# Attention layer: other slots for the block transposes, value loads in quarters, LayerNorm one slot later

## The chip, the cores and the metric

The kernel runs on one core of a Trainium2 chip. The metric is the device time of one execution in microseconds; the median of several executions counts.

## The reference

Four layers over 4096 nodes with 256 features. Each is `x = layernorm(x + layer(x, adj))`. The change is in layer 0 alone, a masked multi-head attention (4 heads of 64):

```
q, k, v = split(x @ Wqkv + bqkv)                    # per head: 4096 x 64
scores  = q k^T * 64**-0.5 + graph_bias * adj       # 4096 x 4096 per head
scores  = where(adj == 0, -1e9, scores)
out     = softmax(scores) @ v                       # heads side by side
x1      = layernorm(x + out @ Wout + bout)
```

Layers 1 to 3 need `adj` with nodes on the other axis as well; layer 0 therefore also writes a transposed copy, `adjT`, to memory on the side.

## The kernel before

Layer 0 first makes keys and values for all nodes (the first 100 us). It then walks over 16 **chunks** of 256 query rows. A chunk has 4 heads, a head has 8 **beats** (a beat is a 128 x 1024 piece of scores), and four beats make a **side**: 8 sides in a chunk, sides 2h and 2h+1 for head h. Within a side the **slot** r runs from 0 to 3; (side, r) names a slot. The work is software pipelined and each engine runs its own program in order:

- **TensorE** (`tensor_program`): per side four score pieces S0 to S3 (L580, four matmuls each), for a head ahead by 12 beats, and four groups of transposes T0 to T3 of earlier probabilities (L593), in the order S0 T0 S1 T1 T2 S2 T3 S3; then in every side one small projection or q matmul or neither, and two quarters of `aggregate` (L606, 32 matmuls, probabilities times values). Three PSUM places are used in turn, so S0 needs the score reads up to slot 2 of the side before, S1 those up to slot 3, T1 needs the read of S0, and S2 the read of S1.
- **VectorE** (`vector_program`): in each slot it reads one score piece (L866: adds the bias, keeps the maximum), and then does what the tables give to that slot: bias pieces of the next chunk (`MAKE_BIAS`, sides 4 to 6, L817 with a mask from GpSimd, L828 and L830 alone), `start_acc`, `add_step`, `finish_q`, the LayerNorm of the chunk before, and `turn_block`: an in-place transpose (L886) of one 128 x 512 block of `adj` in 32 x 32 squares.
- **ScalarE** (`scalar_program`): exponentials (L717), copies of the transposed probabilities to SBUF (L726), and it issues the loads of the next head's values (L766).
- **GpSimd** (`gpsimd_program`): masks from newly loaded bias pieces (L503), the power of the LayerNorm (L129) and the store of the chunk's result (L495).
- **SyncE** (`sync_program`) issues the other transfers in one fixed order: at the start of each slot the store of every block that was turned in the slot before (four DMAs each, L404, after waiting for the transpose), then the load of the block three further on (L394), after waiting for the store that frees its place; then, in sides 3 and 4, one bias piece of the next chunk (L383, after the last read of the old piece), and twice in a chunk a load of x rows (L471, L474).

There are four places for blocks and the load runs three blocks ahead of the transpose. The table `BLOCKS_AT` says how many blocks are turned in which slot; it holds 17 blocks for a chunk, 256 in all:

```
def store_block(b):      # L396: waits block_turned >= b + 1, then 4 DMAs
def store_turned(c, side, r):
    for b in blocks_in(c, side, r):
        store_block(b)
        if b + 3 < BLOCKS:
            wait(sync, block_stored[(b + 3) % BLOCK_PLACES], ...)   # store of b - 1
            load_block(b + 3)
```

Of the kernel before, what the change touches and what calls it, by code (L numbers as in the profile page):

```python
# [26 lines left out]
H = 4  # L27
HD = D // H
NT = N // P
# [119 lines left out]
def layer0_attention(nc, shared, x, adj, Wqkv, bqkv, Wout, bout, graph_bias, v_heads, value_stored, x1, x1_stored, adjT):  # L149
# [20 lines left out]
    AHEAD = 12  # L170
    EXP_AHEAD = 5
    TWINS = BEATS // 2
    HALF_TILES = NT // 2
    PT_SLOTS = 4
    BIAS_LOAD = 12
    HALF = PIECE // 2
# [22 lines left out]
    SCORE_STEP = (0, 2, 5, 7)  # L199
    TURN_STEP = (1, 3, 4, 6)  # L200
    SIDE_STEPS = 2 * SIDE
    BLOCKS_AT = {(0, 0): 1, (0, 2): 1, (1, 0): 1, (1, 2): 1, (2, 1): 1, (2, 2): 1, (2, 3): 1, (3, 0): 1, (3, 1): 1, (3, 2): 1, (4, 0): 1, (4, 2): 1, (5, 0): 1, (6, 3): 1, (7, 0): 1, (7, 1): 1, (7, 2): 1}
    CHUNK_BLOCKS = sum(BLOCKS_AT.values())
    WIDE = (3, 6)
    NARROW = tuple(i for i in range(BEATS) if i not in WIDE)
    x_tiles, adj_tiles, x1_tiles, w_rows = tiles_of(x), tiles_of(adj), tiles_of(x1), tiles_of(Wqkv)
    with ExitStack() as ctx:
        sp = Space(nc, ctx, "at")
# [4 lines left out]
        q = sp.sb("q", [P, 3, 2, CN], F32R)  # L213
# [5 lines left out]
        values = sp.sb("values", [P, TWINS, NT // TWINS, HD])  # L219
        pT = sp.sb("pT", [P, PT_SLOTS, GROUP * CN])  # L220
        acc = sp.sb("acc", [P, CT, D])
# [10 lines left out]
        ln = LayerNorm(sp, CT)  # L232
# [51 lines left out]
        inv_ready = sp.sem("inv_ready")  # L284
        turned = sp.sem("turned")
        pT_ready = sp.sem("pT_ready")
        value_loaded = [sp.sem(f"value_loaded{q}") for q in range(2)]
        aggregated = sp.sem("aggregated")
        oT_ready = sp.sem("oT_ready")
        projected = sp.sem("projected")  # L290
# [1 line left out]
        acc_ready = sp.sem("acc_ready")  # L292
# [82 lines left out]

        def sync_program(sync, early):
            def load_values(h, q):
                sync.dma_start(values[:, 2 * q:2 * q + 2, :, :], v_heads[h][:, q * HALF_TILES:(q + 1) * HALF_TILES, :])\
                    .then_inc(value_loaded[q], 16)

            def load_bias(c, i):
                t, pp = piece_at(i)
# [53 lines left out]
            for u in range(RUN_PLACES, RUNS):  # L436
                load_run(u)
                load_bias(0, u)
            for q in range(2):
                for k in range(2):  # L440
                    sync.wait_ge(value_stored[k], 16 * H * 2 * (q + 1))
                load_values(0, q)

            sync.wait_ge(run_turned, RUNS)
# [11 lines left out]
            def body(c, last):  # L456
                for h, half, side, j0 in sides():
                    for r in range(SIDE):
                        at = BEATS * h + j0 + r
                        if r:  # L460
                            store_turned(c, side, r - 1)
                        elif side:
                            store_turned(c, side - 1, SIDE - 1)
                        elif c:
                            store_turned(c - 1, SIDES - 1, SIDE - 1)
                        if last:
                            early(sync, at)
                            continue
                        if h == 1 and half == 0 and r == 1:
                            sync.wait_ge(acc_start, CT * (c + 1))  # L470
                            sync.dma_start(xs[:], x_tiles[:, bass.ds((c + 1) * CT, CT), :]).then_inc(x_loaded, 16)  # L471
                        if h == H - 1 and half == 1 and r == 1:
                            wait(sync, wide_used, len(WIDE) * (c + 1))
                            sync.dma_start(xs[:], x_tiles[:, bass.ds((c + 1) * CT, CT), :]).then_inc(x_loaded, 16)  # L474
                        if BIAS_LOAD <= at < BIAS_LOAD + BEATS:
                            i = at - BIAS_LOAD
                            sync.wait_ge(score_read, CHUNK_BEATS * c + (H - 1) * BEATS + i + 1)
                            load_bias(c + 1, i)
            chunks(sync, body)

        def gpsimd_program(pool):
# [32 lines left out]
        def tensor_program(pe, early):  # L514
# [82 lines left out]
            def aggregate(c, h, q):  # L597

                s = H * c + h
                if q == 0:  # L600
                    wait(pe, oT_ready, s)
                pe.wait_ge(value_loaded[q // 2], 16 * (s + 1))
                pe.wait_ge(pT_ready, BEATS * s + 2 * (q + 1))
                for a in range(2 * GROUP):
                    side, slot = a % 2, (2 * q + a // GROUP) % PT_SLOTS
                    last = pe.matmul(o_bank[side * HD:(side + 1) * HD, 0:CN], values[:, q, a, :],  # L606
                                     pT[:, slot, a % GROUP * CN:(a % GROUP + 1) * CN], start=q == 0 and a < 2,
                                     stop=q == TWINS - 1 and a >= 2 * GROUP - 2)
                last.then_inc(aggregated, 1)
# [71 lines left out]
        def scalar_program(act):  # L681
# [68 lines left out]
            def body(c, last):  # L750
                for h, half, side, j0 in sides():
                    s = H * c + h
                    has_before = not is_first(c, h)
                    G = SIDES * c + side

                    def exps(r):
                        j = j0 + r + EXP_AHEAD
                        if not (last and h + j // BEATS >= H):
                            exponentials(*unit_after(c, h, j // BEATS), j % BEATS)

                    if half == 0 and has_before:
                        keep_oT(s - 1)
                    if has_before if half == 0 else not (last and h == H - 1):
                        q = 1 - half
                        act.wait_ge(aggregated, TWINS * (s + half - 1) + 2 * (q + 1))
                        act.dma_start(values[:, 2 * q:2 * q + 2, :, :],  # L766
                                      v_heads[(h + half) % H][:, q * HALF_TILES:(q + 1) * HALF_TILES, :])\
                           .then_inc(value_loaded[q], 16)
                    keep_pT(s, j0, turn_place(G, 0), is_first(c, h))
                    exps(0)  # L770
                    keep_pT(s, j0 + 1, turn_place(G, 1), is_first(c, h))
                    if half == 1 and h == 1 and not last:
                        keep_xT(c + 1)
                    keep_pT(s, j0 + 2, turn_place(G, 2), False)
                    keep_pT(s, j0 + 3, turn_place(G, 3), False)
                    if half == 1 and h % 2 and not (last and h + 3 >= H):
                        keep_q(*unit_after(c, h, 3))
                    for r in range(1, SIDE):
                        exps(r)
# [3 lines left out]
        def vector_program(dve, early):  # L783
# [104 lines left out]
            def start_acc(c):  # L888

                wait(dve, x1_stored, 16 * c)  # L890
                dve.wait_ge(x_loaded, x_loads(c, False))
                for t in range(CT):
                    dve.tensor_tensor(acc[:, t, :], xs[:, t, :], bo[:], ALU.add).then_inc(acc_start, 1)
# [38 lines left out]
            def body(c, last):  # L932
                for h, half, side, j0 in sides():
                    s = H * c + h
                    before = unit_after(c, h, -1)
                    has_before = not is_first(c, h)
                    G = SIDES * c + side
                    for r in range(SIDE):
                        j = j0 + r + AHEAD
                        if not (last and h + j // BEATS >= H):  # L940
                            read_scores(*unit_after(c, h, j // BEATS), j % BEATS, score_place(G, r))
                        if r == 1:
                            if half == 1:
                                invert_sums(s, h % 2)
                            if side == 1 and c:
                                ln.normalise(dve, acc, c - 1)
                        if r == 0 and side == 2:
                            start_acc(c)
                        if r == 3:
                            if half == 0 and has_before:  # L950
                                add_step(s - 1, before[1], before[1] % 2, before[0])
                            if side == 0 and c:
                                dve.wait_ge(acc_ready, s)
                                ln.statistics(dve, acc, c - 1)
                            if half == 1 and h % 2 and not (last and h + 3 >= H):
                                for e in range(2):
                                    finish_q(*unit_after(c, h, 3), e)
                        if (side, r) in MAKE_BIAS and not last:
                            i = MAKE_BIAS[side, r]
                            if i in WIDE:  # L960
                                make_wide_bias(c + 1, i)
                            else:
                                make_bias(c + 1, i)
                        for b in blocks_in(c, side, r):
                            turn_block(b)
                        if last:
                            early(dve, SIDE * side + r)
# [1057 lines left out]
```

## Time and profile before

| what | value |
|---|---|
| median of 3 runs | 3053.57 us (3050.59 to 3062.02) |
| profiled execution, time | 3062.02 us |
| profiled execution, span | 3060.1 us |
| busy: TensorE, VectorE, ScalarE, GpSimd | 2959.7, 2104.1, 1885.9, 756.0 us |
| TensorE clock granted, mean | 0.993 |
| bytes moved | 534.41 MB, 175 GB/s over the span |

The profiled execution is one of the three runs. Its own time is 1.9 us over its span, and 8.4 us over the median. An engine's busy time is the sum of its instructions' durations; SyncE only issues and waits. In the timelines a bracket gives the idle time before a group and what ended it.

### The profile page before, as it was taken

To read this page: it belongs to the slowest core of one execution; us is meant where nothing else is said; L and a number is where in the kernel's file an instruction comes from. 1 tells how busy PE (TensorE), PEld (TensorE's weight loads), DVE (VectorE), ACT (ScalarE), POOL (GpSimd) and SP (SyncE) were. 2 spreads that over 40 slices of the span, in tenths; PEclk is the share of its full clock that TensorE was granted. 3 is DMA by queue.
4 is the path that set the end of the run, shared out by engine and by line. 5 is a ranking of instruction groups with operands and counts; after the bars stand their busy time and mean duration, and the time that the engine had idled before them with its cause. 6 is when DMAs were issued, how large, how long until landed. Compare 5 with 4: busy or idle time off the path is not lost.

```text
span 3060.1 us, 45164 instructions
## 1 busy us (share of the span) xinstructions
PE 2959.7 (97%) x16612; PEld 2186.8 (71%) x16612; DVE 2104.1 (69%) x3607; ACT 1885.9 (62%) x2705; POOL 756.0 (25%) x454
## 2 busy tenths in 40 slices
PE   8999999999999999999998899999999999999998
PEld 5677777777777777777776555555558888788887
DVE  6677777777777777777766977777636545565464
ACT  4677777777777777777775677777653333433332
POOL 2123311333113321233210355555501001000000
PEclk9999999999999999999999999999999999999999
DMA  5699998899989998999947243333079988989882
GB/s 184 137 181 193 186 191 175 187 192 207 169 186 190 187 205 178 179 192 195 197 100 278 88 145 137 124 138 138 21 178 212 217 199 201 218 204 218 203 196 59
DMA packets 707435, 534.41 MB, mean 175 GB/s; under 512 B 563728, under 2 KB 603920, under 8 KB 690832
## 3 DMA queue, kind: packets, MB, share of 16 engines
q1 hardware_dynamic: 682176, 445.00, 65.1%
q10 hardware_dynamic: 18144, 66.07, 8.0%
q0 software_dynamic: 6896, 20.45, 2.3%
q8 instruction: 133, 2.18, 0.3%
q14 instruction: 86, 0.70, 0.1%
HBM read 443.29 MB, written 88.08 MB: 174 GB/s over the span
## 4 chain that ended last, share of the span: by engine, by line
PE 68%; DMA 11%; DVE 7%; issue 5%; SPq 4%; POOL 3%; ACT 2%; POOLq 0%; DVEq 0%; ACTq 0%
PE gl_four L1475 12%; PE at_o L606 9%; PE gl_quad L1528 7%; PE gl_quad L1529 7%; PE gl_quad L1530 7%; PE at_turn L580 6%; PE at_turn L593 5%; DMA adjT<-at_probs 4%; PE at_score L580 3%; PE gl_quad L1458 3%; DMA at_probs<-in_adj 3%; PE at_score L593 3%; SPq L404 3%; DMA at_bias<-in_adj 2%; POOL at_masked L503 2%
## 5 line engine op out<-in xcount | busy, mean ns | idle before, releaser
L717 ACT ACTIVATE at_probs<-at_probs,at_minus_max 128x1024 f32<-128x1024 f32 x512 | 581.6, 1139 | 9.6 <-DVE at_minus_max L871 8.7
L866 DVE CUSTOM_DVE_ANT_0 at_probs<-at_turn,at_bias 128x1024 f32<-128x1024 f32 x336 | 407.1, 1212 | 172.4 <-PE at_turn L580 167.3
L503 POOL TENSOR_SCALAR at_masked<-at_bias 128x512 bf16<-128x512 f32 x180 | 365.6, 2043 | 630.9 <-DMA at_bias<-in_adj 624.7
L726 ACT ACTIVATE at_pT<-at_turn 128x1024 f32<-128x1024 f32 x342 | 346.0, 1024 | 252.2 <-PE at_turn L593 251.9
L606 PE MATMUL at_o<-at_pT,at_values 128*64 128x256 f32 x4096 | 470.3, 382 | 0.0
L1475 PE MATMUL gl_four<-gl_early,gl_first_wh 128*128 128x512 f32 x1024 | 460.8, 593 | 6.0 <-ACT gl_early L1596 6.0
L1621 ACT ACTIVATE gl_split<-gl_units 128x1024 fp32r<-128x1024 f32 x256 | 263.7, 1055 | 278.6 <-PE gl_quad L1530 278.6
L580 PE MATMUL at_turn<-at_kT,at_q 128*128 128x512 f32 x1344 | 397.7, 418 | 22.6 <-DVE at_maxima L866 22.6
L1528 PE MATMUL gl_quad<-gl_split,gl_rows_hi 128*128 128x512 f32 x1024 | 403.0, 394 | 6.0 <-DVE gl_split L1809 6.0
L606 PEld LDWEIGHTS at_o<-at_pT,at_values 128*64 128x64 f32 x4096 | 282.5, 137 | 172.8 <-issue 43.2
L1529 PE MATMUL gl_quad<-gl_split,gl_rows_hi 128*128 128x512 f32 x1024 | 399.2, 390 | 0.0
L1530 PE MATMUL gl_quad<-gl_split,gl_rows_lo 128*128 128x512 f32 x1024 | 399.0, 390 | 0.0
L1809 DVE TENSOR_TENSOR gl_split<-gl_units,gl_split 128x1024 fp32r<-128x1024 f32 x256 | 306.2, 1222 | 116.3 <-ACT gl_split L1621 115.9
L593 PE MATMUL at_turn<-all_ident,at_probs 128*128 128x128 f32 x2736 | 351.2, 274 | 7.1 <-DVE at_maxima L866 4.5
L593 PEld LDWEIGHTS at_turn<-all_ident,at_probs 128*128 128x128 f32 x2736 | 315.4, 141 | 47.4 <-DVE at_maxima L866 11.5
L1475 PEld LDWEIGHTS gl_four<-gl_early,gl_first_wh 128*128 128x128 f32 x1024 | 184.6, 190 | 190.8 <-issue 184.1
L1171 POOL TENSOR_SCALAR gl_first_weights<-gl_first_weights 128x1024 f32<-128x1024 f32 x57 | 237.3, 4163 | 267.4 <-ACT gl_first_weights L1578 267.4
L580 PEld LDWEIGHTS at_turn<-at_kT,at_q 128*128 128x128 f32 x1344 | 228.7, 190 | 87.8 <-issue 29.1
L866 DVE CUSTOM_DVE_ANT_0 at_probs<-at_score,at_bias 128x1024 f32<-128x1024 f32 x176 | 213.3, 1212 | 89.7 <-PE at_score L580 87.2
L726 ACT ACTIVATE at_pT<-at_score 128x1024 f32<-128x1024 f32 x170 | 174.0, 1024 | 125.2 <-PE at_score L593 125.2
L886 DVE STREAM_TRANSPOSE at_probs<-at_probs 128x512 f32<-128x512 f32 x256 | 180.4, 705 | 73.6 <-DMA at_probs<-in_adj 73.4
L1596 ACT ACTIVATE gl_early<-gl_quad 128x1024 f32<-128x1024 f32 x128 | 130.9, 1023 | 155.8 <-PE gl_quad L1458 155.8
(135 smaller groups left out, 3880.6 us busy)
## 6 DMA issues: line engine op xcount, KB each, us to landing
gl_units<-adjT SPq DMA_DIRECT2D x512, 256.0 KB, 7.9
at_bias<-in_adj SPq DMA_DIRECT2D x128, 512.0 KB, 6.1
at_probs<-in_adj SPq DMA_DIRECT2D x256, 256.0 KB, 5.4
adjT<-at_probs SPq DMA_DIRECT2D x1024, 64.0 KB, 4.9
gl_first_weights<-in_adj SPq DMA_DIRECT2D x32, 2048.0 KB, 8.2
at_values<-v_heads ACTq DMA_DIRECT2D x126, 512.0 KB, 5.6
gl_early<-x SPq DMA_DIRECT2D x160, 128.0 KB, 2.7
x<-gl_early POOLq DMA_DIRECT2D x64, 128.0 KB, 2.7
```

The source lines that it names most:

```text
L503: pool.tensor_scalar(masked[:, g % MASKS, :], part, 0.0, MASKED / SCALE, ALU.is_equal, ALU.mult)\
L580: last = pe.matmul(place[:, at], q[:, q_place(h), part, t * P:(t + 1) * P], kT[:, h, col:col + BANK], start=part == 0, stop=part == 1)
L593: last = pe.transpose(place[:, a * CN + t * P:a * CN + (t + 1) * P], ring[:, place_in_ring(s, m // BEATS), t, m % BEATS * P:(m % BEATS + 1 ...
L606: last = pe.matmul(o_bank[side * HD:(side + 1) * HD, 0:CN], values[:, q, a, :], pT[:, slot, a % GROUP * CN:(a % GROUP + 1) * CN], start=q ...
L717: act.activation(part, part, ACT.Exp, bias=minus_max[:, k, t:t + 1], scale=1.0, accum_out=sums[:, k, t, pp:pp + 1]).then_inc(prob_ready, 1)
L726: act.activation(pT[:, j % PT_SLOTS, :], place[:], ACT.Copy).then_inc(pT_ready, 1)
L866: dve.tensor_tensor_reduce(out=ring[:, place_in_ring(u, pp), t, :], in0=place[:], in1=bias[:, t, at], scale=SCALE, scalar=LOWEST, op0=ALU. ...
L1475: last = pe.matmul(out_bank1[c % 2][half], wh[:, m * D + half * P:m * D + (half + 1) * P], pT[:, g % PT_RING, part * CN:(part + 1) * CN], ...
L1528: pe.matmul(out_bank3[r % 2][half], rows_hi[:, at], block_hi, start=first, stop=False)
L1529: pe.matmul(out_bank3[r % 2][half], rows_hi[:, at], block_lo, start=False, stop=False)
L1530: last = pe.matmul(out_bank3[r % 2][half], rows_lo[:, at], block_hi, start=False, stop=final)
L1809: dve.tensor_tensor(split3[:, slot, 1, :], tiles[:, n, part:part + 2 * CN], split3[:, slot, 0, :].bitcast(F32), ALU.subtract).then_inc(lo3 ...
```

## The change

Four edits, all in `layer0_attention`:

1. `BLOCKS_AT`: the same 17 blocks of a chunk lie in other slots. By side, before: 2, 2, 3, 3, 2, 1, 1, 3; after: 3, 3, 3, 2, 0, 0, 2, 4. After, all are in slots 1 and 3, with up to three in one slot.
2. The values of the next head are loaded in four DMAs of 256 KB in place of two of 512 KB, each with its own semaphore and issued once its own quarter has been aggregated.
3. The LayerNorm statistics of the chunk before go from (0, 3) to (1, 1), its normalisation from (1, 1) to (1, 3).
4. `start_acc` goes from (2, 0) to (2, 1), and the load of x rows that waits for it from the second to the third slot of side 2.

```diff
-    BLOCKS_AT = {(0, 0): 1, (0, 2): 1, (1, 0): 1, (1, 2): 1, (2, 1): 1, (2, 2): 1, (2, 3): 1, (3, 0): 1, (3, 1): 1, (3, 2): 1, (4, 0): 1, (4, 2): 1, (5, 0): 1, (6, 3): 1, (7, 0): 1, (7, 1): 1, (7, 2): 1}
+    BLOCKS_AT = {(0, 1): 1, (0, 3): 2, (1, 3): 3, (2, 1): 1, (2, 3): 2, (3, 1): 1, (3, 3): 1, (6, 3): 2, (7, 1): 1, (7, 3): 3}
...
-        value_loaded = [sp.sem(f"value_loaded{q}") for q in range(2)]
+        value_loaded = [sp.sem(f"value_loaded{q}") for q in range(TWINS)]
...
             def load_values(h, q):
-                sync.dma_start(values[:, 2 * q:2 * q + 2, :, :], v_heads[h][:, q * HALF_TILES:(q + 1) * HALF_TILES, :])\
-                    .then_inc(value_loaded[q], 16)
+                at = slice(q * (NT // TWINS), (q + 1) * (NT // TWINS))
+                sync.dma_start(values[:, q, :, :], v_heads[h][:, at, :]).then_inc(value_loaded[q], 16)
...
-            for q in range(2):
+            for q in range(TWINS):
                 for k in range(2):
-                    sync.wait_ge(value_stored[k], 16 * H * 2 * (q + 1))
+                    sync.wait_ge(value_stored[k], 16 * H * (q + 1))
                 load_values(0, q)
...
-                        if h == 1 and half == 0 and r == 1:
+                        if h == 1 and half == 0 and r == 2:
                             sync.wait_ge(acc_start, CT * (c + 1))
...
-                pe.wait_ge(value_loaded[q // 2], 16 * (s + 1))
+                pe.wait_ge(value_loaded[q], 16 * (s + 1))
...
-                    if has_before if half == 0 else not (last and h == H - 1):
-                        q = 1 - half
-                        act.wait_ge(aggregated, TWINS * (s + half - 1) + 2 * (q + 1))
-                        act.dma_start(values[:, 2 * q:2 * q + 2, :, :],
-                                      v_heads[(h + half) % H][:, q * HALF_TILES:(q + 1) * HALF_TILES, :])\
-                           .then_inc(value_loaded[q], 16)
+                    for q in (2, 3) if half == 0 else (0, 1):
+                        if has_before if half == 0 else not (last and h == H - 1):
+                            act.wait_ge(aggregated, TWINS * (s + half - 1) + q + 1)
+                            at_q = slice(q * (NT // TWINS), (q + 1) * (NT // TWINS))
+                            act.dma_start(values[:, q, :, :], v_heads[(h + half) % H][:, at_q, :])\
+                               .then_inc(value_loaded[q], 16)
...
-                            if side == 1 and c:
-                                ln.normalise(dve, acc, c - 1)
-                        if r == 0 and side == 2:
-                            start_acc(c)
+                            if side == 1 and has_before and c:
+                                dve.wait_ge(acc_ready, s)
+                                ln.statistics(dve, acc, c - 1)
+                            if side == 2:
+                                start_acc(c)
                         if r == 3:
...
-                            if side == 0 and c:
-                                dve.wait_ge(acc_ready, s)
-                                ln.statistics(dve, acc, c - 1)
+                            if side == 1 and c:
+                                ln.normalise(dve, acc, c - 1)
```

## Rows read from the trace of the kernel before

**Rows 1.** TensorE's waits in 122 to 1600 us: total us, times, longest.

```profile
PE at_turn L580 <- DVE at_maxima L866: 22.0, 13, 3.9
PE at_score L580 <- DVE at_maxima L866: 10.7, 6, 2.8
PE at_turn L593 <- DVE at_maxima L866: 3.2, 5, 1.6
PE at_score L593 <- DVE at_maxima L866: 1.5, 2, 1.3
```

**Rows 2.** Stretches: length, busy us (instructions) by engine, clock, DMA share, GB/s.

```profile
122.00:1600.00 1478.00, 1440.30 (x10155) 1112.34 (x10155) 1114.10 (x2091) 1085.11 (x1596) 388.32 (x210) 1.00 0.90 184
756.00:769.80 13.80, 12.42 (x88) 9.27 (x86) 11.77 (x20) 8.39 (x12) 6.65 (x4) 1.00 0.65 155
```

**Rows 3.** VectorE's timeline: two `start_acc` of successive chunks, both in slot (2, 0).

```profile
709.58 0.75 DVE L893 TENSOR_TENSOR at_acc<-at_xs,at_bo 128x256 f32<-128x256 f32 x2
...
805.51 0.76 DVE L893 TENSOR_TENSOR at_acc<-at_xs,at_bo 128x256 f32<-128x256 f32 x2
```

**Rows 4.** VectorE's waits in 122 to 1600 us for blocks and for masks.

```profile
DVE at_probs L886 <- DMA at_probs<-in_adj: 73.4, 51, 3.1
DVE at_bias L817 <- POOL at_masked L503: 34.0, 50, 2.1
```

**Rows 5.** TensorE's timeline: S2 of side 6, then S0 and T1 of side 0.

```profile
760.61 1.20 PE L580 MATMUL at_score<-at_kT,at_q 128*128 128x512 f32 x4 [1.38 <-DVE at_maxima L866]
...
780.15 1.19 PE L580 MATMUL at_turn<-at_kT,at_q 128*128 128x512 f32 x4
...
782.99 1.03 PE L593 MATMUL at_turn<-all_ident,at_probs 128*128 128x128 f32 x8
```

**Rows 6.** VectorE's timeline: slots (3, 0), (6, 0), (7, 2), and (0, 0) twice.

```profile
720.32 1.23 DVE L866 CUSTOM_DVE_ANT_0 at_probs<-at_turn,at_bias 128x1024 f32<-128x1024 f32 x1 [2.62 <-PE at_turn L580]
...
758.53 0.75 DVE L817 SCALAR_TENSOR_TENSOR at_bias<-at_bias,at_gain,at_masked 128x512 f32<-128x512 f32 x1 [0.66 <-POOL at_masked L503]
...
777.15 0.71 DVE L886 STREAM_TRANSPOSE at_probs<-at_probs 128x512 f32<-128x512 f32 x1 [1.82 <-DMA at_probs<-in_adj]
...
781.50 1.23 DVE L866 CUSTOM_DVE_ANT_0 at_probs<-at_turn,at_bias 128x1024 f32<-128x1024 f32 x1 [0.60 <-PE at_turn L580]
782.64 0.09 DVE L866 DVE_READ_ACCUMULATOR2_ANT at_maxima<- 128x1 f32 x1
```

**Rows 7.** SyncE's timeline, its DMA issues: the last bias load, then blocks from (6, 3).

```profile
756.25 0.72 SPq L383 DMA_DIRECT2D at_bias<-in_adj  x1
...
769.86 2.36 SPq L404 DMA_DIRECT2D adjT<-at_probs  x4
772.26 0.52 SPq L394 DMA_DIRECT2D at_probs<-in_adj  x1
772.83 2.19 SPq L404 DMA_DIRECT2D adjT<-at_probs  x4
...
780.37 1.56 SPq L394 DMA_DIRECT2D at_probs<-in_adj  x1
...
789.85 3.30 SPq L404 DMA_DIRECT2D adjT<-at_probs  x4
```

**Rows 8.** DMA, 122 to 1483 us: queues (packets, MB, share), issues (KB, us to landing).

```profile
q1 hardware_dynamic: 560716, 190.99, 74.4%
q10 hardware_dynamic: 16183, 58.95, 16.2%
...
at_probs<-in_adj SPq DMA_DIRECT2D x238, 256.0 KB, 5.4
at_values<-v_heads ACTq DMA_DIRECT2D x112, 512.0 KB, 5.7
```

**Rows 9.** ScalarE's timeline at the start of side 2: a value load, then the next copy.

```profile
707.22 0.33 ACTq L766 DMA_DIRECT2D at_values<-v_heads  x1
709.20 1.03 ACT L726 ACTIVATE at_pT<-at_score 128x1024 f32<-128x1024 f32 x1 [1.61 <-PE at_score L593]
```

More of the change, by code:

```diff
@@ L172, in layer0_attention @@
     TWINS = BEATS // 2
-    HALF_TILES = NT // 2
     PT_SLOTS = 4
```

## The prediction

> **What bounds the kernel now.** I read the stretch of the 16 chunks first, since nothing else is edited. TensorE is busy for 1440.3 of 1478 us there at full clock [rows 2], so it sets the pace. Next come its waits [rows 1]: all four lines of any size name VectorE's score read L866, 22.0 + 10.7 + 3.2 + 1.5 = 37.4 us. One chunk lasts 805.51 - 709.58 = 95.93 us [rows 3], so the stretch is 15.4 chunks and TensorE waits 2.4 us in each. Nothing of TensorE waits for values. What can be won is at most those 2.4 us a chunk; what can be lost is open.
>
> Why are the reads late? VectorE's own waits [rows 4] name two suppliers, masks from GpSimd (34.0 us) and blocks from DMA (73.4 us). The TensorE wait of the chunk I followed (1.38 us, [rows 5]) is in side 6, just after VectorE had waited 0.66 us for a mask [rows 6]. Sides 5 and 6 are where VectorE makes the bias and is nearly full: 11.77 us of work in a stretch of 13.80 [rows 2]. The masks are late since the bias loads stand in SyncE's queue behind block stores and block loads: the last one is issued at 756.25 [rows 7], in the middle of the masks' use. The waits for blocks mostly fall where VectorE has time in hand, so most of the 73.4 us costs nothing.
>
> The last view is the DMA's. The 16 engines have a share of 0.90 over the whole stretch at only 184 GB/s [rows 2], and one hole, side 6 with 0.65. So blocks are limited by packets, not bytes.
>
> **The parts, in us per chunk.**
>
> *Blocks out of sides 4 and 5: a gain.* Three transposes of 0.71 [rows 6] leave the crowded sides, and SyncE has no block to store or await between the last bias loads, so masks are ready before they are wanted. With the 0.66 wait and the 0.71 block at (5, 0) gone, nearly all of the 1.38 wait goes; I leave 0.5 of the 2.4 in each chunk. Gain 1.9; its bounds are 0 (masks still late) and 2.4.
>
> *Blocks in bunches: a loss.* Number the blocks from (6, 3): the new table turns #1 and #2 at (6, 3), #3 at (7, 1), #4 to #6 at (7, 3), #7 at (0, 1), #8 and #9 at (0, 3), #10 to #12 at (1, 3), #13 at (2, 1), #14 and #15 at (2, 3). #1 to #3 lie ready; #(n+3) is loaded only behind the store of #n. In the old trace SyncE needs from the first store at 769.86 to the sixth at 789.85 for five blocks: a cadence of 4.0 us a block, 2.97 for the first (769.86 to 772.83, engines idle before) and 4.25 for the four others. The load after a store is issued 2.4 us after it began (772.26), and lands 5.4 us after issue [rows 7, 8]. The old table already had #6's load at 780.37, 10.5 us after the first store, but turned that block a side later.
>
> Now the deadlines, on the same clock. The read of slot (0, 0) began at 781.50 and ended at 782.73 at most, its accumulator being read from 782.64; T1, which needs it, began at 782.99: 0.35 us to spare [rows 5, 6]. TensorE comes 0.9 earlier (1.38 less the 0.5 left). So #6 has to be turned by 781.50 - 0.9 + 0.35 = 780.95. Store #1 starts at 768.2: 769.86 less about 1.7 of mask waits and block work (34.0 / 15.4 = 2.2 of mask waits is the most). With cadence c the load of #(n+3) is issued at 768.2 + (n - 1)c + 2.4, and the block is turned 5.4 + 0.71 later:
>
> - #6 (n = 3): 776.7 + 2c, late by 2c - 4.2.
> - #15 (n = 12): 776.7 + 11c, due before the read of (3, 0), 720.32 + 95.93 - 0.9 + 0.35 = 815.7 [rows 3, 6]; late by 11c - 39.0, in which the lateness at #6 is contained.
>
> The greater of the two is TensorE's new wait. For c I have two readings. The seen one is 4.0. The other is packet time: the SP queue took 74.4% of 1361 us = 1013 us, from which I take 112 bias loads (8 a chunk, the size of a value load) at a value load's 16.2% x 1361 / 112 = 1.97 us, and 28 loads of x at half of it: 765 us for 238 blocks, 3.2 us each [rows 8]. The values' 16.2% leaves 0.84 of the engines: 3.8 us. I take 3.9: #6 late by 3.6, #15 by 3.9. Loss 3.9. Bounds of c: 3.2 (engines for blocks alone) gives 2.2, 4.25 gives 7.8.
>
> Waiting itself inside slots 1 to 3 is cheap, for the next read due is S0's of the next side. That is why I price only the bunches before (0, 0) and (3, 0). Behind a late block stand, on VectorE, the next read, and on SyncE all later stores and the bias loads; the first two bias loads come after #15's queue, about 2 to 3 us later than now, the others earlier.
>
> *Value loads in quarters.* Eight more issues of 0.33 us a chunk on ScalarE, one in each side, each ahead of a copy before which it now idles 1.61 us [rows 9]: nothing; were that cover gone, 8 x 0.33 = 2.6 a chunk. The last wait (two quarters aggregated in the side before, or all four) is the old one. The packets become half as long, 128 more per load. A block is 4 x 512 + 128 packets in 3.2 us of 16 engines, 0.024 us a packet, so 128 more cost at most 128 x 0.024 / 16 = 0.19 us a load, 1.5 a chunk of DMA time; I take 0. The Trainium skill ("DMA: Bandwidth & Descriptors", Specifications) puts the least size for line rate at 512 B, by which pieces of 2 KB cost nothing extra; by the row's bound the cadence would grow by some 2%. No run yet shows which.
>
> *LayerNorm, `start_acc`, the x rows.* The same instructions, moved to slots 1 and 3, which have time in hand: nothing. Two queues they are moved past: GpSimd issues the result's store two slots later, and `start_acc` waits for it; SyncE's x load is now behind #13's store and the load of #16, and TensorE's transposes of x in side 3 wait for it. Both were hidden by most of a side; if SyncE is late by a block (4.0), the second may show, so it counts in the upper range, 0 to 2.
>
> **Sum.** -1.9 + 3.9 = +2.0 a chunk. The pattern occurs 15 times (the last chunk turns one block): +30 us. On the profiled 3062.0 that is 3092; on the median, 8.4 below it, 3084.
>
> **Rivals.**
>
> - *The blocks arrive in time, faster.* Break-even is a loss of 1.9, 2c - 4.2 = 1.9, c about 3.1, close to the 2.97 of the first block on idle engines. Below 2.1 no wait is left and the change is -1.9 x 15 = -28: 3025. For it: the bunches come where no bias load runs. Against it: sustained 4.25 there. The Trainium skill (same page, Specifications) gives a fabric ceiling of 435 GB/s; by it 0.5 MB of a block takes 1.2 us and this rival holds. The share of 0.90 at 184 GB/s disagrees.
> - *The waits trade places.* c from 3.1 to 3.4: between no change and +0.7 a chunk, under 11 us: about 3058.
> - *The queue falls behind.* c = 4.25, the x load late and the masks no earlier: 7.8 - 1.9 = 5.9 a chunk, +88: 3142. The mean share of 0.90 speaks for it, with sides 4 and 5 now leaving the engines idle and the same transfers squeezed into the rest; against it, lateness itself gives the queue time.
>
> **How the numbers follow.** The forecast (3065 to 3115 is its own range, c from 3.4 to 4.1) gets 0.46, the falling-behind rival 0.13, the trade 0.17, the faster one 0.24. Less than 0.5%, 15 us, is about what this kernel's measurement can't tell from no change. Slower 0.59, same 0.17, faster 0.24. The range 3020 to 3130 holds the faster rival and cuts the far end of the slow one.
>
> **What would show it.** VectorE's waits for masks near 0 and TensorE's waits in sides 5 and 6 gone. VectorE's waits for blocks well above 73.4 us, with the longest above 3.1, sitting at (7, 3) and (2, 3), each followed by a TensorE wait at T1 or S1. A chunk of about 98 us. A DMA share near 0.5 in sides 5 and 6. I am wrong if the block waits stay inside slot 3's idle time, which would show as SyncE's cadence at 3 us, or if x rows or values appear among TensorE's waits.

## The result, and the profile after

The kernel after takes 3180.93 us (median of four runs, 3180.02 to 3185.33; a fifth, of 6838.51 us, is left out as disturbed) against 3054.12 before: a ratio of 1.0414, 95% interval 1.0386 to 1.0443. Slower was forecast, but 30 us of it, not 127, and the time lies outside the range. The profiled execution took 3181.8 us. Line numbers after are one lower than before.

TensorE's waits after, from 122 us to the end of the 16 chunks (total us, times, longest), answer to [rows 1]:

```profile
PE at_turn L592 <- DVE at_maxima L865: 52.4, 23, 4.6
PE at_mixed L550 <- DMA at_xs<-in_x: 28.6, 14, 4.1
PE at_score L592 <- DVE at_maxima L865: 26.2, 12, 4.1
PE at_turn L579 <- DVE at_maxima L865: 9.4, 10, 1.0
PE at_score L579 <- DVE at_maxima L865: 5.5, 5, 1.7
```

The 32.7 us of waits in the score matmuls (30.3 of them at S2 of side 6) are down to 14.9. Two kinds have grown or are new: 78.6 us at T1 (the transposes L592, after a late read of slot 0), against 4.7 before, and 28.6 us for rows of x. The sum is 122.1 against 37.4.

The same stretch, up to the same matmul as in [rows 2], and four pieces of it (length; busy us and instructions of PE, weight loads, DVE, ACT, POOL; clock; DMA share; GB/s), answer to [rows 2]:

```profile
122.00:1722.20 1600.20, 1478.08 (x10155) 1138.62 (x10155) 1123.55 (x2089) 1092.26 (x1596) 396.93 (x210) 0.97 0.82 170
834.00:838.00 4.00, 1.49 (x7) 1.49 (x8) 3.09 (x5) 0.72 (x2) 0.00 (x0) 0.78 1.14 213
836.30:839.50 3.20, 2.99 (x14) 2.99 (x15) 1.51 (x5) 0.99 (x1) 0.00 (x0) 0.50 1.07 157
773.30:777.00 3.70, 3.68 (x27) 3.40 (x28) 1.11 (x1) 1.97 (x3) 0.00 (x0) 1.00 1.03 155
806.00:818.00 12.00, 10.34 (x77) 8.15 (x77) 10.90 (x19) 8.39 (x12) 6.55 (x4) 1.00 0.15 43
```

The stretch is 122.2 us longer (1600.2 against 1478.0). 84.7 of that are TensorE's waits, and 37.8 are TensorE's busy time, which rose from 1440.3 to 1478.1 for the same 10155 matmuls. The mean clock is 0.97 there against 1.00. Right behind a wait of 3.05 us for VectorE the granted clock was 0.50 (836.3 to 839.5), which is the lower of its two levels, 1.2 in place of 2.4 GHz. Summed over the stretch, the trace has TensorE at that level for 95.6 us, and before for 13.7. Half of the difference, 41 us, is the price if TensorE always worked in that time; it waited in a part of it, and 37.8 were measured. Not every long wait has this behind it: after the one of 3.23 us at 773.32 the clock stayed at 1.00. The hole in the DMA, in side 6, is now 12 us at 0.15.

VectorE's waits, answer to [rows 4]:

```profile
DVE at_probs L885 <- DMA at_probs<-in_adj: 206.1, 98, 5.4
...
DVE at_bias L816 <- POOL at_masked L502: 0.7, 1, 0.7
```

Masks are in time; the waits for blocks went from 73.4 to 206.1 us.

One chunk of the kernel after. VectorE, the bunch at (7, 3) and the read of (0, 0) behind it; then (2, 1), (2, 3) and the reads of side 3. It answers to [rows 6]:

```profile
829.99 1.30 DVE L885 STREAM_TRANSPOSE at_probs<-at_probs 128x512 f32<-128x512 f32 x2
834.48 0.71 DVE L885 STREAM_TRANSPOSE at_probs<-at_probs 128x512 f32<-128x512 f32 x1 [3.19 <-DMA at_probs<-in_adj]
835.22 1.23 DVE L865 CUSTOM_DVE_ANT_0 at_probs<-at_turn,at_bias 128x1024 f32<-128x1024 f32 x1
...
866.33 0.71 DVE L885 STREAM_TRANSPOSE at_probs<-at_probs 128x512 f32<-128x512 f32 x1 [3.27 <-DMA at_probs<-in_adj]
...
875.32 0.71 DVE L885 STREAM_TRANSPOSE at_probs<-at_probs 128x512 f32<-128x512 f32 x1 [4.19 <-DMA at_probs<-in_adj]
875.96 1.19 DVE L865 CUSTOM_DVE_ANT_0 at_probs<-at_turn,at_bias 128x1024 f32<-128x1024 f32 x1
```

TensorE's timeline, what these two late reads hold up, and a wait for rows of x in the chunk before; it answers to [rows 5]:

```profile
773.32 0.63 PE L550 MATMUL at_mixed<-all_ident,at_xs 128*128 128x128 f32 x4 [3.23 <-DMA at_xs<-in_x]
...
836.51 1.97 PE L592 MATMUL at_turn<-all_ident,at_probs 128*128 128x128 f32 x8 [3.05 <-DVE at_maxima L865]
838.27 1.71 PE L592 MATMUL at_score<-all_ident,at_probs 128*128 128x128 f32 x8
...
840.75 1.03 PE L592 MATMUL at_turn<-all_ident,at_probs 128*128 128x128 f32 x8
...
877.22 1.97 PE L592 MATMUL at_turn<-all_ident,at_probs 128*128 128x128 f32 x8 [4.24 <-DVE at_maxima L865]
```

Both waits are T1's, as forecast, at (0, 0) and at (3, 0). The same eight transposes take 1.97 us just after the wait and 1.03 some 4 us later.

SyncE's issues in that chunk, from the first store after (6, 3) and then around (1, 3) to (2, 1); they answer to [rows 7]:

```profile
818.92 3.08 SPq L403 DMA_DIRECT2D adjT<-at_probs  x4
...
829.38 1.16 SPq L393 DMA_DIRECT2D at_probs<-in_adj  x1
...
842.38 2.16 SPq L403 DMA_DIRECT2D adjT<-at_probs  x4
...
853.32 0.95 SPq L393 DMA_DIRECT2D at_probs<-in_adj  x1
857.14 2.11 SPq L403 DMA_DIRECT2D adjT<-at_probs  x4
859.29 0.64 SPq L393 DMA_DIRECT2D at_probs<-in_adj  x1
859.97 5.37 SPq L403 DMA_DIRECT2D adjT<-at_probs  x4
...
869.20 0.51 SPq L393 DMA_DIRECT2D at_probs<-in_adj  x1
869.76 4.80 SPq L403 DMA_DIRECT2D adjT<-at_probs  x4
...
875.22 0.49 SPq L470 DMA_DIRECT2D at_xs<-in_x  x1
```

#6's load is issued 10.5 us after the first store (829.38 - 818.92), where the recorded formula gives 10.2, and the cadence to the seventh store is (842.38 - 818.92) / 6 = 3.9, as recorded. What the prediction did not have: SyncE then stands idle for 2.9 us (854.27 to 857.14), as no block is turned yet, and starts afresh with #10, and two of the stores take 5.37 and 4.80 us to issue. #15's load comes 12.1 us after #10's store began, and the x load last of all, at 875.22.

### The profile page after: what moved, and what is told of

It is laid out like the page before. It is cut to its first block, busy times and chain, and to the rows that moved or that the text cites. A ratio compares the mean times of both kernels' runs of the same rounds, so it can differ in the third digit from the quotient of the medians.

```text
span 3180.1 us, 45294 instructions
## 1 busy us (share of the span) xinstructions
PE 2997.9 (94%) x16612; PEld 2212.2 (70%) x16612; DVE 2115.4 (67%) x3607; ACT 1893.3 (60%) x2705; POOL 764.6 (24%) x454
## 4 chain that ended last, share of the span: by engine, by line
PE 60%; DMA 13%; DVE 12%; SPq 7%; issue 5%; ACT 2%; POOL 1%; DVEq 0%; POOLq 0%; ACTq 0%
PE gl_four L1474 11%; PE gl_quad L1527 7%; PE gl_quad L1528 7%; PE gl_quad L1529 7%; PE at_o L605 5%; DMA adjT<-at_probs 5%; PE at_turn L579 5%; SPq L403 5%; PE at_turn L592 5%; DVE at_probs L865 4%; DMA at_probs<-in_adj 4%; PE gl_quad L1457 3%; PE at_score L579 3%; DVE at_bias L816 2%; PE at_score L592 2%
## 5 line engine op out<-in xcount | busy, mean ns | idle before, releaser
L502 POOL TENSOR_SCALAR at_masked<-at_bias 128x512 bf16<-128x512 f32 x180 | 374.2, 2093 | 582.2 <-DMA at_bias<-in_adj 535.1
L1620 ACT ACTIVATE gl_split<-gl_units 128x1024 fp32r<-128x1024 f32 x256 | 263.8, 1055 | 278.6 <-PE gl_quad L1529 278.6
L592 PE MATMUL at_turn<-all_ident,at_probs 128*128 128x128 f32 x2736 | 366.8, 281 | 56.0 <-DVE at_maxima L865 53.6
L592 PEld LDWEIGHTS at_turn<-all_ident,at_probs 128*128 128x128 f32 x2736 | 327.0, 145 | 101.9 <-DVE at_maxima L865 68.5
L1808 DVE TENSOR_TENSOR gl_split<-gl_units,gl_split 128x1024 fp32r<-128x1024 f32 x256 | 306.3, 1222 | 116.4 <-ACT gl_split L1620 116.0
L1527 PEld LDWEIGHTS gl_quad<-gl_split,gl_rows_hi 128*128 128x128 f32 x1024 | 192.3, 188 | 46.6 <-DVE gl_split L1808 6.8
```

The source lines that it names most:

```text
L502: pool.tensor_scalar(masked[:, g % MASKS, :], part, 0.0, MASKED / SCALE, ALU.is_equal, ALU.mult)\
L592: last = pe.transpose(place[:, a * CN + t * P:a * CN + (t + 1) * P], ring[:, place_in_ring(s, m // BEATS), t, m % BEATS * P:(m % BEATS + 1 ...
L1527: pe.matmul(out_bank3[r % 2][half], rows_hi[:, at], block_hi, start=first, stop=False)
L1808: dve.tensor_tensor(split3[:, slot, 1, :], tiles[:, n, part:part + 2 * CN], split3[:, slot, 0, :].bitcast(F32), ALU.subtract).then_inc(lo3 ...
```

## The experiments

Each ratio is against the kernel before on the same chip: its median was 3062.5 us beside e1 to e4, 3064.4 beside e5 to e8, 3058.2 beside e9 to e12 and 3059.6 beside e13 and e14. PE waits and PE busy are TensorE's, over the same matmuls in every kernel (the stretch of chunks above), and sums by side give each wait to the side of the matmul that waited. They come from one profiled run of each kernel.

**The parts of the change, one or two at a time.**

```diff
 e1_blocks: before, with the BLOCKS_AT of after
 e2_no_blocks: after, with the BLOCKS_AT of before
 e3_values: before, with the value loads of after
 e4_norm: before, with LayerNorm, start_acc and x load as in after
```

> The kernel before with the new block table alone. Theory A (late blocks): the bunches at (7, 3) and at (1, 3) to (2, 3) make TensorE wait about 2.4 and 3 us a chunk at T1 of sides 0 and 3 whatever else is edited, plus some 2.5 us a chunk of matmuls at a lower granted clock behind these waits; only the 28.6 us of waits for x rows should shrink, since that load is issued one slot earlier. 3125 to 3160 us. Rival B (the value loads in quarters slow all transfers): under 3080 us.

> The kernel after with the old block table: quarters and the later LayerNorm remain. Theory A: within 15 us of 3054, or slightly above if the x rows, loaded one slot later, are now waited for. Rival B: over 3090 us. Rival C (the x load and start_acc one slot later are a cost of their own): 3054 + 28 = about 3082 us.

> The kernel before with value loads in quarters alone. Theory A: 3054 within 10 us (bound from packets: 1.5 us of DMA time a chunk, 24 us, were all of it on the path). Rival B: 3085 us or more, with longer waits for blocks and masks.

> The kernel before with LayerNorm, start_acc and the x load one or two slots later, nothing else. Theory A: 3054 within 10 us; TensorE's waits for x rows under 5 us in all, since with the old table only one block's store and load stand ahead of that load. Rival C: about 3082 us, with x rows among TensorE's waits.

| kernel | median us | ratio (95%) | PE waits | PE busy | DVE waits for blocks |
|---|---|---|---|---|---|
| before | 3054.12 | 1 | 37.4 | 1440.3 | 73.4 |
| e1, table | 3153.05 | 1.0293 (1.0277 to 1.0308) | 105.8 | 1463.7 | 198.3 |
| e2, all but the table | 3097.34 | 1.0113 (1.0097 to 1.0128) | 64.1 | 1453.6 | 114.6 |
| e3, values | 3073.10 | 1.0036 (1.0023 to 1.0049) | 46.2 | 1447.7 | 74.9 |
| e4, LayerNorm, x | 3099.48 | 1.0105 (1.0078 to 1.0133) | 63.1 | 1455.1 | 114.5 |
| after | 3180.93 | 1.0414 (1.0386 to 1.0443) | 122.1 | 1478.1 | 206.1 |

The table is the largest part, 2.9%, and with the rest, 1.1%, it makes up the whole. Its time is what theory A expected, its place is not: 45.3 us of waits are in side 0 and 12.4 at T1 of side 3. e2 and e4 missed what theory A expected of them: moving LayerNorm and the x load, priced at nothing, cost 1.05%. e2 by itself can't tell rival B from rival C, since its 1.0113 lies between them. e3 can: the value loads cost 0.36%, against nothing in my sum, so rival B is too large. Rival C has about the size of e4 (1.0105) and not the place: x rows are hardly among TensorE's waits in e2 (1.2 us) and not at all in e4, which both wait in sides 4 to 6. In e1 the masks are still late (52.5 us), although no block stands in sides 4 and 5, so the table alone doesn't bring the gain I counted on.

**The x load ahead of the stores, and the same blocks without bunches.**

```diff
 e5_x_first, on after: the x load of side 2 ahead of that slot's store_turned
+                        if side == 2 and r == 2 and not last:
+                            sync.wait_ge(acc_start, CT * (c + 1))
+                            sync.dma_start(xs[:], x_tiles[:, bass.ds((c + 1) * CT, CT), :]).then_inc(x_loaded, 16)
                         if r:
                             store_turned(c, side, r - 1)
...
-                        if h == 1 and half == 0 and r == 2:
...
 e6_spread, on before: as many blocks per side as after, one in a slot
+    BLOCKS_AT = {(0, 1): 1, (0, 2): 1, (0, 3): 1, (1, 1): 1, (1, 2): 1, (1, 3): 1, (2, 1): 1, (2, 2): 1, (2, 3): 1, (3, 1): 1, (3, 3): 1, (6, 2): 1, (6, 3): 1, (7, 0): 1, (7, 1): 1, (7, 2): 1, (7, 3): 1}
```

> The kernel after with its x load issued ahead of the block stores of that slot instead of behind them. Theory A (the load is late only because it queues behind a block's store and the next load): the 28.6 us of TensorE waits for x rows go to under 6 and the time falls by 20 to 35 us from 3183, the waits behind blocks staying as they are. Rival B (the load is slow since it runs among full engines, or its time is only handed on to the block behind it): the time falls by less than 10 us, with longer block waits.

> The kernel before with a table that has the same number of blocks in each side as after (3, 3, 3, 2, 0, 0, 2, 4) but at most one in a slot. Theory A (bunches meet a queue that can't run ahead of its four places): since each block frees its place at once, the queue never runs dry, TensorE's waits at T1 shrink from 80 us to under 40, and the time is 3075 to 3110 us, well under the 3153 of the bunched table. Rival B (what counts is the density of blocks in sides 6 to 3, their packets filling the DMA engines): within 15 us of 3153.

e5: 3165.07 us, 1.0320 (1.0267 to 1.0373), with runs from 3140.6 to 3171.4. The waits for x rows are gone from the profile, the ratio is 0.9 points lower and the block waits stay at 206.2, so theory A holds, though the runs spread too widely to fix the size, and the profiled one is the fastest of them. But a wait that was gone in after is back:

```profile
DVE at_bias L816 <- POOL at_masked L502: 29.6, 39, 2.0
```

TensorE's waits in sides 4 to 6 rise with it from 14.9 to 27.4 us. Only the place of the x load differs, so empty sides 4 and 5 are not enough to bring the masks in time; in after it went together with that load's lateness. Why the one helps the other was not tested. The masks are late in every other kernel with that number of blocks by side and stores in pieces of 128 B: 52.5 us in e1, 30.4 in e6, 37.1 in e13 and 44.3 in e14.

e6: 3111.05 us, 1.0163 (1.0124 to 1.0203). With the same number of blocks in each side, bunching them costs the difference to e1, 1.3 points; the other 1.6 remain without any bunch. My expectation, 3075 to 3110, was just missed: TensorE's T1 waits fell from 80.4 to 50.4 us, not under 40. So both theories hold in part, and density is about half. VectorE's waits for blocks are 220.7 us here, more than the 198.3 of e1, and the kernel is faster: their sum does not tell what they cost.

**What sets the cadence: packets.** These two kernels leave out the order in which layers 1 to 3 expect `adjT`, so their result is not the reference's; they serve to time layer 0.

```diff
 e7_long_rows on after, e8_long_rows_old on before: same bytes, rows of 2 KB
-                    at = row_tile % BLOCK_TILES * P + g * SQUARE
-                    sync.dma_start(to[:, row_tile // BLOCK_TILES * BLOCK_SETS + n, :, at:at + SQUARE],
-                                   squares[g * SQUARE:(g + 1) * SQUARE, b % BLOCK_PLACES, :]
-                                   .rearrange("j (k i) -> j k i", i=SQUARE))\
+                    at = (b * SQUARES + g) * BLOCK
+                    sync.dma_start(adjT[:, at:at + BLOCK], squares[g * SQUARE:(g + 1) * SQUARE, b % BLOCK_PLACES, :])\
```

> The kernel after, but each block is stored untouched as 32 rows of 2 KB per DMA in place of 512 pieces of 128 B (same bytes, same four DMAs; the order within adjT is another, so layers 1 to 3 work on permuted data). Theory A (128-byte packets set the cadence of 4 us a block): stores land in under 3 us, the cadence falls under 3 us, block waits all but vanish, 3000 to 3060 us. Rival B (SyncE's issue and the fixed latencies of store and load in series set it): over 3130 us.

> The same long rows in the kernel before (layers 1 to 3 on permuted data). It is the floor for the one above: by theory A the DMA share falls well below 0.9 and masks come in time, 3010 to 3045 us, and with fast stores the new table should be no slower than the old: the two within 20 us of each other. By rival B the two stay 100 us apart.

e7: 3038.46 us, 0.9922 (0.9896 to 0.9948). e8: 3024.93 us, 0.9877 (0.9845 to 0.9908). The rival is out: with the table, the order and the number of DMAs as in after, longer rows alone take away 4.9 points (1.0414 to 0.9922), and the DMA share of the stretch falls from 0.82 to 0.61. SyncE's cadence in e7:

```profile
565.89 1.73 SPq L403 DMA_DIRECT2D adjT<-at_probs  x4
567.67 0.44 SPq L393 DMA_DIRECT2D at_probs<-in_adj  x1
568.15 1.92 SPq L403 DMA_DIRECT2D adjT<-at_probs  x4
570.11 0.45 SPq L393 DMA_DIRECT2D at_probs<-in_adj  x1
570.61 0.43 SPq L471 DMA_DIRECT2D at_xs<-in_x  x1
571.09 1.89 SPq L403 DMA_DIRECT2D adjT<-at_probs  x4
```

That is 2.3 us a block, and 2.9 where an x load stands between. The two kernels are 13.5 us apart in place of 127. One thing of theory A was missed: block waits did not vanish in e7, VectorE's are 57.5 us. TensorE waits behind them for 0.2 us only, but for x rows 11.2 us, which e8 doesn't. TensorE's waits in both hold 14.7 us in the score matmuls of side 6, with no mask late, and in e8 no block either. What is left there is VectorE's own bias work, the 0.98 a chunk that I had put at 0.5.

**LayerNorm and x load apart.**

```diff
 e9_x_later, on before
-                        if r == 0 and side == 2:
+                        if r == 1 and side == 2:
                             start_acc(c)
-                        if h == 1 and half == 0 and r == 1:
+                        if h == 1 and half == 0 and r == 2:
 e10_norm_only, on before: statistics in (1, 1), normalise in (1, 3), start_acc stays in (2, 0)
```

> The kernel before with only start_acc in (2, 1) and the x load in the third slot of side 2. The move of LayerNorm, start_acc and x load together cost about 1.0% (1.0105 with the old table). Theory C (the x load, issued in a pause of SyncE before, now stands between blocks and the bias loads and lands later, which delays both): most of it is here, ratio 1.006 to 1.011, block waits near the 114 us of the joint move. Rival D (the later statistics and normalisation cost, by what VectorE does in side 1): ratio under 1.003.

> The kernel before with only the statistics in (1, 1) and the normalisation in (1, 3). Theory C: no difference, ratio 0.997 to 1.003. Rival D: ratio 1.006 or more, and VectorE's block waits rise from 73 us.

e9: 3090.18 us, 1.0109 (1.0080 to 1.0139). e10: 3082.97 us, 1.0084 (1.0056 to 1.0112). Theory C holds for e9: the x load is issued between blocks, its median from issue to landing goes from 3.2 to 5.5 us, and block waits are 108.7. Its "no difference" for e10 was wrong, and so was rival D's reason. The block waits of e10 are 71.8, and a row that is not in before names the cause:

```profile
DVE at_probs L886 <- DMA at_probs<-in_adj: 71.8, 50, 3.4
DVE at_bias L817 <- POOL at_masked L503: 34.9, 47, 2.3
DVE at_acc L893 <- DMA x<-at_acc: 15.8, 13, 1.7
```

`start_acc` in (2, 0) waits for the store of the chunk before (x<-at_acc), issued by GpSimd two slots later than it was; slot 0 has no time in hand, and TensorE then waits 13.2 us in side 2. In the joint move `start_acc` too is later and that wait is 1.7 us, but the x load is late: each variant pays once, so 1.09 and 0.84 do not add to 1.05.

**A layout with pieces of 512 B.** Each DMA of a block's store now writes, for every partition, 4 pieces of 128 elements in place of 16 of 32; layers 2 and 3 read the tile through a strided view on ScalarE and VectorE.

```diff
 e11_pieces_old on before, e12_pieces on after
-                to = adjT.rearrange("j (s k r) -> j s k r", k=BLOCK_TILES * SQUARES, r=BLOCK)
+                to = adjT.rearrange("j (s q b x) -> j s q b x", q=SQUARES, b=BLOCK_TILES * SQUARES, x=P)
...
-                                   .rearrange("j (k i) -> j k i", i=SQUARE))\
+                                   .rearrange("j (q x) -> j q x", x=P))\
...
+            return tiles[:, n, :].rearrange("p (b k i) -> p k b i", k=KEPT, i=SQUARE)[:, pair % 2 * 2:pair % 2 * 2 + 2, :, :]
```

> The kernel before with adjT laid out so that each block is stored in pieces of 512 B in place of 128 B (a quarter of the packets, same bytes); layers 2 and 3 read it through a strided view on ScalarE and VectorE, and compute the same. Theory A (packets of the stores limit the attention stretch): most of what the long rows gave, ratio 0.985 to 0.993, about 3030 us, if the strided reads are free. Rival: pieces of 512 B cost as much time as four of 128 B, ratio 0.998 or more.

> The same layout in the kernel after. Theory A: with the cadence down, the bunched table loses nearly all of its 4%: 3035 to 3065 us, waits behind blocks under 30 us in all, x rows still among the waits. Rival: above 3120 us.

e11: 3024.63 us, 0.9894 (0.9868 to 0.9920), the fastest kernel of this study that computes the whole reference, ahead of both. e12: 3048.19 us, 0.9966 (0.9951 to 0.9981). In e11 TensorE waits 14.7 us for VectorE in the stretch, all in side 6, and VectorE 0.6 us for blocks. The strided reads are free: 1055 ns on ScalarE and 1222 on VectorE, as before. In e12 18.2 us of waits for x rows are left, its largest item. VectorE's waits for blocks are 71.8 us there and not under 30, but TensorE waits only some 2 us behind them. A piece of 512 B means larger pieces and fewer packets at once; no run tells which of the two it is.

**Are the two waits independent?**

```diff
 e13_side7, on before: the new table, side 7 without a bunch
+    (6, 3): 2, (7, 0): 1, (7, 1): 1, (7, 2): 1, (7, 3): 1
 e14_side1, on before: the new table, sides 1 and 2 without a bunch
+    (1, 1): 1, (1, 2): 1, (1, 3): 1, (2, 1): 1, (2, 2): 1, (2, 3): 1
```

> The kernel before with the new table (1.0293 against before), but with the four blocks of side 7 in one slot each, so that only the bunches in sides 0 to 3 are left. My recorded sum held the wait at (0, 0) to be contained in the one at (3, 0): then nothing is won, ratio 1.026 or more. The other reading (SyncE finds nothing to do before a bunch, since it can't load ahead of four places, so each bunch has a wait of its own): the 37 us at (0, 0) shrink, with their share of the clock, ratio 1.012 to 1.022.

> The kernel before with the new table, but with the three blocks of side 1 and the three of side 2 in one slot each, so that the bunches of side 7 and side 0 are left. By the recorded sum the wait at (3, 0) goes and the one at (0, 0) stays: ratio about 1.026. By the other reading each has its own: the waits in T1 of side 3 go, those of side 0 stay near 2.4 us a chunk, ratio 1.012 to 1.022, and the two kernels of this call together win about what the fully spread table won (1.0293 to 1.0163).

| kernel | ratio (95%) | sides 7 and 0 | sides 1 to 3, reads | x rows | sides 4 to 6 |
|---|---|---|---|---|---|
| e1 | 1.0293 (1.0277 to 1.0308) | 45.3 | 20.2 | 0 | 40.3 |
| e13 | 1.0208 (1.0164 to 1.0252) | 34.7 | 22.9 | 0 | 32.1 |
| e14 | 1.0268 (1.0232 to 1.0305) | 53.7 | 11.1 | 0 | 32.7 |
| after | 1.0414 (1.0386 to 1.0443) | 37.4 | 41.2 | 28.6 | 14.9 |

Neither reading holds alone. Without the bunches of sides 1 and 2 (e14), the waits in sides 1 to 3 halve and those at (0, 0) grow. The ratio of 1.0268 is what the recorded sum said, but its interval overlaps that of e1, so it is not shown that anything was won. Without the bunch at (7, 3) (e13) 0.85 points are won, and the waits in sides 1 to 3 stay, as the other reading said. Even so 34.0 us remain at T1 of (0, 0): four blocks in the four slots before it, behind the two at (6, 3), are enough for most of that wait. And the 41.2 us in sides 1 to 3 of after are not the table's alone, which has 20.2 there. The rest came with the value loads and the later LayerNorm; with the x load ahead of the stores (e5) 37.8 are still there.

## Why the prediction was wrong

By its own steps, per chunk. From one `start_acc` to the next a chunk takes 105.5 us in after and 97.3 before, on the mean of the 15; 98 was forecast for after.

- *What bounds the kernel, and where the new waits would sit.* Right: T1 behind (0, 0) and behind (3, 0), VectorE's waits for blocks far over 73.4 us, the hole in the DMA in sides 5 and 6. Wrong in one point of it: "if x rows [...] appear among TensorE's waits" was put among the signs of error, and they do, with 28.6 us.
- *Blocks out of sides 4 and 5.* The masks are in time (0.7 us) as forecast, and the waits at score matmuls fell from 2.1 a chunk to 0.98, not to 0.5. That is a gain of about 1.5 in place of 1.9, with the small waits elsewhere. The cause that I gave, no blocks in sides 4 and 5, is not enough for it, so that this part of the forecast came out is luck: e5, with the same table and value loads, has late masks again (29.6 us), and so have e1, e6, e13 and e14.
- *Blocks in bunches, at #6.* The formula held: late by 3.6 forecast, 3.05 waited in the chunk shown, and 37.4 / 15 = 2.5 over all. The cadence of 3.9 was met.
- *Blocks in bunches, at #15.* **This step failed.** I took the wait at (3, 0) as containing that at (0, 0), by one unbroken cadence, so that #15 would add 0.3 to #6's 3.6. After has both waits: 2.5, and another 41.2 / 15 = 2.7 in sides 1 to 3, in sum 5.2 for 3.9. SyncE can't work ahead of four places and ran dry before (1, 3), and from there the cadence was (869.76 - 857.14) / 3 = 4.2. That the value loads and the result's store on the same engines lengthened it is not shown. With the table alone (e1) the two places have 65.5 / 15 = 4.4. e13 and e14 show the two waits to be coupled but not contained.
- *LayerNorm, start_acc, x rows.* **This price of 0 failed**, with 0 to 2 in the upper range: 1.9 a chunk of waits for x rows in after, and alone the three moves cost 1.05% (e4), some 2.1 a chunk with the clock. The rows that should have priced it are SyncE's. Before, the x load falls into a pause, between 707.92 and 712.13; after, it stands behind #13's store:

```profile
706.91 1.01 SPq L394 DMA_DIRECT2D at_probs<-in_adj  x1
710.36 0.40 SPq L471 DMA_DIRECT2D at_xs<-in_x  x1
712.13 1.97 SPq L404 DMA_DIRECT2D adjT<-at_probs  x4
```

- *Value loads*, priced at 0. They cost 0.36% alone, 0.7 a chunk. In e3 their queue's share is 18.1% of 1478 us for 240 loads of 256 KB, 1.11 us each, so 2.23 us for what took 1.97 before: 0.26 dearer, over my bound of 0.19. By the Trainium skill ("DMA: Bandwidth & Descriptors", Specifications) both 4 KB and 2 KB are above the 512 B for line rate; the difference disagrees with reading that as free.
- *The clock.* **The sum had no term for it.** TensorE's waits went up by 84.7 us and the stretch by 122.2: the rest, 37.8 or 2.5 a chunk, is the same matmuls at a lower granted clock. Before had waits of up to 3.9 us as well, 26 in all, and 13.7 us at the lower level; after has 64, and 95.6 us. Of the 92 us that the stretch took beyond the forecast 30 this is the largest single term.

Together: 5.6 of waits in place of 2.0, and 2.5 for the clock, is 8.1 a chunk by 15: 122 us. The misses are 0.4 at the gain, 1.3 at #15, 1.9 for x rows and 2.5 for the clock.

On the rivals: "falls behind" was nearest (3142) and named the late x load. Its sum is not its own condition's: with "the masks no earlier" the gain of 1.9 should not be in it, and 7.8 a chunk gives 3171. The faster one is out; what it needed, a cadence of 2.1 to 3 us, came only with longer rows (e7), and the time then was 3038. Stores in rows of 512 B did as well as rows of 2 KB (e11 and e8, 3024.63 and 3024.93 us), and both better than 128 B; by the Trainium skill ("DMA: Bandwidth & Descriptors", Specifications), where 512 B is the least size for line rate, the runs agree. The equal times are those of kernels that no longer wait for blocks. The DMA share of the stretch, 0.66 in e11 and 0.61 in e8 against 0.90 before, says that 512 B still costs the engines a little more than 2 KB.

## What to carry to other kernels

When a queue with few places feeds an engine in order, ask of every bunch how far the queue can have worked ahead when it begins, and price each bunch from there; a mean cadence hides it. Price a moved DMA by what stands before it in its queue at the new place, and by who waits for what it carries. Price new waits of TensorE at more than their length: here 85 us of them came with 38 us of slower matmuls. Where DMA engines are full at low GB/s, look at the size and number of packets first: the layout of a side product (a quarter of the packets, no byte less) won more than any placing of its blocks in slots that was tried here.

## What the runs showed of the hardware

TensorE's granted clock fell at waits of a few microseconds: the eight transposes behind a wait of 3.05 us took 1.97 us in place of 1.03, at a granted clock of 0.50. Most of the long waits had this behind them, but not all (the one at 773.32 not). Over the kernels TensorE's busy time for the same matmuls rose with its waits: 37.4 us of waits and 1440.3 busy before, 69.9 and 1449.9 in e6, 97.5 and 1463.9 in e14, 122.1 and 1478.1 after. It does not follow their sum alone, as e9 has 54.8 and 1458.0. And the four stores of a block, of 64 KB in 512 pieces of 128 B each, held SyncE for up to 5.37 us in the chunk shown, where rows of 2 KB took 1.7 to 1.9 in the rows shown. The DMA share was 0.9 and more at that place, so full engines are the likely cause; no run separates them from the number of pieces. Everything behind such a store in SyncE's order is late too.
